# Flamingo gated attention with soft mixture of experts: the front rebuilt around an f32 product

### Which function is being tuned?

```python
xq = quant_dequant_act_1x128(layernorm(x))      # fp8 e4m3 in blocks of 1 x 128, scaled back to f32
wq = quant_dequant_weight_128x128(ctx_2048)     # fp8 e4m3 in blocks of 128 x 128
x  = x + tanh(g_xattn) * einsum('emk,enk->emn', xq, wq)

x_ln = layernorm(layernorm(x)) * gamma + beta
x_n, mu_n = l2norm(x_ln) * scale, l2norm(mu, 0)
logits   = einsum('bnd,des->bnes', x_n, mu_n)
dispatch = softmax(logits, axis=1)              # over the tokens
combine  = softmax(logits over all slots)
slot_in  = einsum('bnd,bnes->besd', x_ln, dispatch)
h        = gelu(einsum('besd,edh->besh', slot_in, W1) + b1)
slot_out = einsum('besh,ehd->besd', h, W2) + b2
x = x + tanh(g_ffn) * einsum('bsd,bns->bnd', slot_out, combine)
```

### Which lines change?

- The host lays `x` and `ctx` out by partition; `x` tile 0 is loaded first, the weights in two transfers instead of four, the three scalars in one, gamma and beta in one.
- The weights and the tokens are both scaled back to f32 after the rounding (`weights_back`, `tokens_back`, `scale_back`); the split of the weights into two f32r parts is gone. The product of a tile is four f32 matmuls summed in one bank, and there is one gate for each tile.
- VectorE does all of the rounding (`round_rows`) and all statistics of x. GpSimd keeps the roots, the low parts of W1 and mu, and the sums; ScalarE no longer takes statistics.
- The order of work on every engine up to the loop over the experts is a new one; the tile 3 turn of x comes ahead of the tile 2 turn of u. The warm-up matmuls are f32, 128 columns wide, and wait for nothing.

```diff
-        PRODUCT_BANKS = [bank["slots0"], bank["z"], bank["acc1"]]
+        PRODUCT_BANKS = [bank["slots0"], bank["z"]]
...
-            wT_hi, wT_lo = sb1("wT_hi", [P, KD, N], F32R), sb1("wT_lo", [P, KD, N], F32R)
-            xT = sb1("xT", [P, 2, KD, P], F32R)
+            w_rows = sb1("w_rows", [P, KD, N])
+            xT = sb1("xT", [P, 2, KD, P])
+            magic = sb1("magic", [P, 2, D])
             x_rest = sb1("x_rest", [P, NT - OT, D])
-            magic = sb1("magic", [P, NT, D])
-            rows = sb1("rows", [P, NT + 1, D])
-            gam, bet = sb1("gam", [P, D]), sb1("bet", [P, D])
...
-        TURNS = [("x", 0), ("x", 1), ("u", 0), ("x", 2), ("u", 1), ("u", 2), ("x", 3), ("u", 3)]
+        TURNS = [("x", 0), ("x", 1), ("u", 0), ("x", 2), ("u", 1), ("x", 3), ("u", 2), ("u", 3)]
+        ROUNDED = [4, 0, 1, 2, 3, 5, 6, 7]
...
-        def make_magic(engine, eng, n):
-            engine.wait_ge(q_step_done[n], 1)
-            m = magic[:, n % NT, :]
-            eng.tensor_scalar(m, m, 2.0 ** -6, 1.5 * 2.0 ** 20, ALU.max, ALU.mult).then_inc(q_step_done[n], 1)
-        def add_magic(engine, eng, n):
-            engine.wait_ge(q_step_done[n], 2)
-            a = row(n)
-            eng.tensor_tensor(a, a, magic[:, n % NT, :], ALU.add).then_inc(q_added[n], 1)
-        def take_magic(engine, eng, n):
-            engine.wait_ge(q_added[n], 1)
-            a = row(n)
-            eng.tensor_tensor(a, a, magic[:, n % NT, :], ALU.subtract).then_inc(q_rounded[n], 1)
+        def scale_back(engine, eng, t):
+            engine.wait_ge(q_rounded[NT + t], 1)
+            scaled_blocks(eng, NT + t, dequant).then_inc(x_hat_done[t], 1)
...
-            for t in range(NT):
-                sp.dma_start(rows[:, t, :], ctx_w[t * P:(t + 1) * P, :]).then_inc(ctx_in[t], 16)
-            sp.dma_start(x_tile(0), x[0:P, :]).then_inc(x_in[0], 16)
-            for dst, src in ((gx, g_xattn), (gf, g_ffn), (sc_in, scale)):
-                sp.dma_start(dst[:, :], src.partition_broadcast(P)).then_inc(consts_in, 16)
-            for t in range(1, NT):
-                sp.dma_start(x_tile(t), x[t * P:(t + 1) * P, :]).then_inc(x_in[t], 16)
+            sp.dma_start(x_tile(0), x[:, 0:D]).then_inc(x_in[0], 16)
+            for i in range(2):
+                pair = slice(i * KD // 2, (i + 1) * KD // 2)
+                sp.dma_start(w_rows[:, pair, :], ctx_w[:, pair, :]).then_inc(ctx_in[i], 16)
+            sp.dma_start(x_tile(1), x[:, D:2 * D]).then_inc(x_in[1], 16)
+            sp.dma_start(x_rest[:, :, :], x[:, OT * D:].rearrange("p (t d) -> p t d", d=D)).then_inc(x_in[2], 16)
             load_w1(0)
-            for dst, src in ((gam, gamma), (bet, beta)):
-                sp.dma_start(dst[:, :], src.partition_broadcast(P)).then_inc(gains_in, 16)
+            sp.dma_start(gains_bc[:, :, :].rearrange("p a d -> p (a d)"), gains.partition_broadcast(P)).then_inc(gains_in, 16)
...
-            for n in range(NT, 2 * NT):
-                sp.wait_ge(q_rounded[n], 1)
             load_w2(0)
             load_w2(1)
-            sp.wait_ge(turned, len(TURNS))
-            sp.wait_ge(squares_done, NT)
...
             root(0, 0, x_var_done, x_rstd_done)
             scale_rows(pool, nc.gpsimd, 1)
-            add_magic(pool, nc.gpsimd, 0)
-            x_mean(1)
-            take_magic(pool, nc.gpsimd, 0)
-            x_mean(2)
-            x_root(1)
-            take_magic(pool, nc.gpsimd, 1)
-            add_magic(pool, nc.gpsimd, 2)
-            add_magic(pool, nc.gpsimd, 4)
-            x_root(2)
-            take_magic(pool, nc.gpsimd, 2)
-            add_magic(pool, nc.gpsimd, 3)
-            take_magic(pool, nc.gpsimd, 3)
+            root(0, 1, x_var_done, x_rstd_done)
             low_w1(pool, nc.gpsimd, 0, 0)
-            add_magic(pool, nc.gpsimd, 5)
-            x_mean(3)
+            low_w1(pool, nc.gpsimd, 0, 1)
+            root(1, 0, var_done, rstd_done)
+            low_w1(pool, nc.gpsimd, 0, 2)
+            low_w1(pool, nc.gpsimd, 0, 3)
+            root(0, 2, x_var_done, x_rstd_done)
             low_w1(pool, nc.gpsimd, 1, 0)
-            take_magic(pool, nc.gpsimd, 5)
-            low_w1(pool, nc.gpsimd, 0, 2)
-            root(1, 0, var_done, rstd_done)
-            low_w1(pool, nc.gpsimd, 0, 1)
-            low_w1(pool, nc.gpsimd, 0, 3)
             low_w1(pool, nc.gpsimd, 1, 1)
+            root(1, 1, var_done, rstd_done)
             low_w1(pool, nc.gpsimd, 1, 2)
+            low_w1(pool, nc.gpsimd, 1, 3)
+            low_w1(pool, nc.gpsimd, 2, 0)
             low_w1(pool, nc.gpsimd, 2, 1)
-            x_root(3)
+            low_w1(pool, nc.gpsimd, 2, 2)
             low_w1(pool, nc.gpsimd, 2, 3)
-            root(1, 1, var_done, rstd_done)
-            low_w1(pool, nc.gpsimd, 2, 2)
-            low_w1(pool, nc.gpsimd, 2, 0)
-            scale_rows(pool, nc.gpsimd, 7)
-            add_magic(pool, nc.gpsimd, 7)
+            root(0, 3, x_var_done, x_rstd_done)
+            root(1, 2, var_done, rstd_done)
+            low_mu(pool, nc.gpsimd, 0, 0)
             low_mu(pool, nc.gpsimd, 0, 1)
-            root(1, 2, var_done, rstd_done)
-            take_magic(pool, nc.gpsimd, 7)
+            root(1, 3, var_done, rstd_done)
             sum_squares(0)
             inverse_length(0)
-            low_mu(pool, nc.gpsimd, 0, 0)
-            root(1, 3, var_done, rstd_done)
             inverse_length(1)
             inverse_length(2)
+            low_mu(pool, nc.gpsimd, 0, 3)
+            low_mu(pool, nc.gpsimd, 0, 2)
             inverse_length(3)
-            low_mu(pool, nc.gpsimd, 0, 3)
             mu_root(0)
-            low_mu(pool, nc.gpsimd, 0, 2)
             sum_squares(1)
...
+            def tokens_back(t):
+                act.wait_ge(q_rounded[NT + t], 1)
+                for kb in range(KD):
+                    a = row(NT + t)[:, kb * P:(kb + 1) * P]
+                    ins = nc.scalar.activation(a, a, ACT.Copy, scale=dequant[:, NT + t, kb:kb + 1])
+                ins.then_inc(x_hat_done[t], 1)
...
+            tanh_gains()
             scale_blocks(0)
             scale_blocks(2)
-            sum_x(1)
-            sum_x(2)
+            keep("x", 0)
             scale_blocks(3)
-            spread_x(1)
-            scale_blocks(4)
-            keep_weights(0)
-            spread_x(2)
-            keep_weights(1)
+            weights_back(0)
+            weights_back(1)
+            weights_back(2)
             high_w1(0, 0)
-            tanh_gains()
+            weights_back(3)
             scale_blocks(5)
-            keep_weights(2)
-            keep("x", 0)
+            high_w1(0, 1)
+            high_w1(0, 2)
+            high_w1(0, 3)
+            tokens_back(1)
             high_w1(1, 0)
-            keep_weights(3)
-            sum_x(3)
+            keep("x", 1)
+            keep("u", 0)
+            high_w1(1, 1)
+            high_w1(1, 2)
+            high_w1(1, 3)
             scale_blocks(6)
-            high_w1(0, 1)
-            spread_x(3)
-            high_w1(0, 2)
-            high_w1(1, 1)
+            split_y(0, 0)
+            squares(0)
+            tokens_back(2)
+            high_w1(2, 0)
+            keep("x", 2)
+            high_w1(2, 1)
+            split_y(0, 1)
+            high_w1(2, 2)
+            high_w1(2, 3)
+            split_y(0, 2)
+            keep("u", 1)
+            scale_blocks(7)
+            squares(1)
+            split_y(1, 0)
+            tokens_back(3)
             square_mu(0, 0)
-            keep("x", 1)
-            high_w1(0, 3)
-            high_w1(1, 2)
-            keep("u", 0)
-            high_w1(2, 0)
-            high_mu(0, 0)
-            high_w1(2, 1)
-            high_w1(2, 2)
-            high_w1(1, 3)
-            squares(0)
-            keep("x", 2)
-            high_w1(2, 3)
-            split_y(0, 0)
-            split_y(0, 1)
-            keep("u", 1)
-            split_y(0, 2)
+            keep("x", 3)
+            split_y(1, 1)
             square_mu(0, 1)
-            high_mu(0, 1)
             square_mu(0, 2)
-            split_y(1, 0)
+            split_y(1, 2)
             keep("u", 2)
             square_mu(0, 3)
+            squares(2)
+            high_mu(0, 0)
+            split_y(2, 0)
+            high_mu(0, 1)
             high_mu(0, 2)
-            keep("x", 3)
-            squares(1)
-            split_y(1, 1)
-            squares(2)
+            split_y(2, 1)
             high_mu(0, 3)
-            split_y(1, 2)
-            split_y(2, 0)
+            keep("u", 3)
             squares(3)
-            split_y(2, 1)
             split_y(2, 2)
-            keep("u", 3)
             keep_lengths()
             split_y(3, 0)
             split_y(3, 1)
...
+            def x_norm(t):
+                dve.wait_ge(x_rstd_done, t + 1)
+                nc.vector.tensor_scalar(row(NT + t), x_tile(t), stat[:, 0, t, 6:7], rstd[:, 0, t:t + 1], ALU.subtract, ALU.mult).then_inc(x_normed[t], 1)
...
-            def mask_exponents(n):
```

(259 more changed lines are left out.)

41 lines of the change are left out of this document (13 added, 28 removed).

### Where does the old version spend its time?

How to read it: one execution, slowest core, us unless ns; L and a number is a source line. 1 busy time by engine, 2 the same in 40 slices (tenths; PEclk the granted TensorE clock), 3 DMA queues, 4 the chain that set the end, 5 groups by cost and what they waited for, 6 DMA issues and landing times.

```text
span 215.9 us, 2675 instructions; the slowest of 8 cores (211.6 to 215.9 us)
## 1 busy us (share of the span) xinstructions
PE 173.7 (80%) x857; PEld 141.4 (65%) x857; DVE 150.7 (70%) x290; ACT 101.5 (47%) x218; POOL 115.6 (54%) x122
## 2 busy tenths in 40 slices
PE   0010663689798997999979999799999899999993
PEld 0000441466686885788868887688888688879782
DVE  2388999999998677344997976764618756669522
ACT  2059469039143624126737767132594323855320
POOL 1049797279765957101946687703289223333770
PEclk9999996599999998899997999999999999999998
DMA  6889800000002000082051005511010211110312
GB/s 159 237 288 370 296 11 2 0 0 0 3 2 85 12 0 9 0 296 93 0 190 58 0 0 137 215 39 49 2 52 0 97 49 52 50 49 3 94 52 97
DMA packets 6237, 16.98 MB, mean 79 GB/s; under 512 B 1088, under 2 KB 1088, under 8 KB 5200
## 3 DMA queue, kind: packets, MB, share of 16 engines
q1 hardware_dynamic: 6224, 16.81, 24.0%
HBM read 16.29 MB, written 0.52 MB: 78 GB/s over the span
## 4 chain that ended last, share of the span: by engine, by line
PE 45%; DVE 25%; ACT 13%; issue 8%; DMA 4%; POOL 3%; SPq 1%; ACTq 0%; DVEq 0%; POOLq 0%
PE bank_logits L1027 16%; PE bank_acc L1027 12%; DVE wT_lo L765 4%; DMA x_own<-x 4%; DVE wts_lo L302 3%; PE bank_turn L1027 3%; PE bank_slots L1147 2%; ACT rows L516 2%; ACT mu_squares L572 2%; PE bank_turn L1132 2%; PE bank_acc L1089 2%; ACT wts_hi L559 2%; DVE wts_hi L840 2%; PE bank_z L1027 2%; DVE rows L823 2%
## 5 line engine op out<-in xcount | busy, mean ns | idle before, releaser
L430 POOL TENSOR_SCALAR w_hi<-w_raw 128x512 fp32r<-128x512 f32 x16 | 10.7, 668 | 36.4 <-PE bank_acc L1027 36.3
L1027 PE MATMUL bank_logits<-uT_hi,wts_hi 128*128 128x512 f32 x56 | 23.2, 414 | 2.8 <-DVE wts_lo L302 2.8
L1027 PE MATMUL bank_logits<-uT_hi,wts_lo 128*128 128x512 f32 x56 | 22.7, 405 | 0.0
L1027 PE MATMUL bank_logits<-uT_lo,wts_hi 128*128 128x512 f32 x56 | 22.5, 401 | 0.0
L432 POOL TENSOR_TENSOR w_lo<-w_raw,w_hi 128x512 fp32r<-128x512 f32 x16 | 21.1, 1320 | 1.3
L416 POOL TENSOR_TENSOR mu_squares<-mu_squares 128x1024 f32<-128x1024 f32 x4 | 9.6, 2404 | 21.5 <-ACT mu_squares L572 21.5
L296 POOL TENSOR_TENSOR wts_lo<-wts_raw,wts_hi 128x512 fp32r<-128x512 f32 x15 | 20.2, 1360 | 1.1 <-ACT wts_hi L559 1.1
L602 ACT ACTIVATE e_hi<-bank_turn 128x512 fp32r<-128x512 f32 x16 | 9.5, 591 | 22.8 <-PE bank_turn L1132 22.8
L1089 PE MATMUL bank_acc<-wT_hi 128*128 128x512 f32 x28 | 10.2, 528 | 10.8 <-ACT wT_hi L532 10.8
L559 ACT ACTIVATE wts_hi<-wts_raw 128x512 fp32r<-128x512 f32 x32 | 18.3, 619 | 0.0
L789 DVE TENSOR_TENSOR l_scaled<-bank_logits,inv_bc 128x512 f32<-128x512 f32 x14 | 9.6, 687 | 11.3 <-PE bank_logits L1027 11.3
(11 more groups left out here) (193 smaller groups left out, 532.8 us busy)
## 6 DMA issues: line engine op xcount, KB each, us to landing
wts_raw<-w SPq DMA_DIRECT2D x4, 1024.0 KB, 11.2
wts_raw<-mu SPq DMA_DIRECT2D x4, 1024.0 KB, 8.4
w_raw<-w SPq DMA_DIRECT2D x16, 256.0 KB, 2.6
rows<-ctx_w SPq DMA_DIRECT2D x4, 256.0 KB, 4.0
b_bc<-b SPq DMA_DIRECT2D x4, 256.0 KB, 11.8
x_own<-x SPq DMA_DIRECT2D x2, 256.0 KB, 7.4
x_rest<-x SPq DMA_DIRECT2D x2, 256.0 KB, 7.1
out<-x_own SPq DMA_DIRECT2D x2, 256.0 KB, 2.1
```

The source lines that it names most:

```text
L430: nc.gpsimd.tensor_scalar(w2_hi[:, e % W2_SLOTS, :], w2_raw[:, e % 2, :], 1.0, 1.0, ALU.mult, ALU.mult).then_inc(w2_hi_done, 1)
L1027: ins = nc.tensor.matmul(dst, a, c, start=start and n == 0, stop=stop and n == len(passes) - 1, skip_group_check=not check)
```

### How long did it take before?

| what | value |
|---|---|
| median of 3 runs | 216.99 us (215.91 to 217.83) |
| the profiled execution | 217.73 us, span of its slowest core 215.9 us |
| spans of the 8 cores | 211.6 to 215.9 us |
| busy share of the span | PE 80%, DVE 70%, ACT 47%, POOL 54% |
| busy in 0 to 10 us | DVE 2.65, ACT 1.28, PE 0.37 us |
| busy in 20 to 30 us | DVE 9.77, ACT 4.86, POOL 8.62, PE 6.07 us |
| busy in 30 to 40 us | DVE 9.93, ACT 8.17, POOL 8.22, PE 2.93 us |
| busy in 50 to 60 us | DVE 9.76, ACT 4.77, POOL 8.17, PE 8.91 us |
| busy in 70 to 80 us | DVE 6.64, ACT 4.31, POOL 7.13, PE 10.00 us |
| granted clock of TensorE | 1.00 to 30 us, 0.69 in 30 to 40, 0.80 in 40 to 50, 1.00 to 80 us |

### What was expected?

VectorE was taken to bound the first 85 us; the last root 11 us earlier, minus 7.1 us more on GpSimd, left about 4 us: 217.0 - 4 = 213 us. Predicted 212.8 us, range 207.0 to 217.5.

### What happened to the run time?

New time over old: 1.125, so slower.

The kernel became slower: 243.62 us (243.30 to 245.09, 4 runs) against 216.75 us (215.91 to 217.83, 4 runs), a ratio of 1.125, 95% interval 1.118 to 1.132. The prediction was 212.8 us, in a range of 207.0 to 217.5.

A forecast was written before the change was run, and what follows sets the result against it.

The forecast's parts named there:

- The net on VectorE is about 7 us less work: VectorE in the front: 10.7 and 9 us removed; 8.2, about 3 and 1.4 us added; net about 7 us less.
- An f32 product takes 3.6 us for a tile: TensorE, product of a tile: estimated 0.9 us per f32 matmul in a row, 3.6 us for a tile; early on it waits anyway.
- x arrives first, about 3 us of work moves into the wait for the weights: Start of the front: x arrives first, so about 3 us of work moves into the wait for the weights.
- Tile 0's first projection at about 37 us, from 49.74: Front, walking the new order: tile 0's first projection estimated at about 37 us, from 49.74.
- The last root of the second normalisation at about 67.5 us, from 78.55: End of the front: last root of the second normalisation estimated at about 67.5 us, from 78.55, 11 us earlier.
- 7.1 us more on GpSimd behind the last root: GpSimd, last root to last inverse length: sum of squares, one more inverse length, two low parts of mu add 7.1 us.
- Everything behind the front just shifts: Rest of the kernel: everything behind the front only shifts, by the remaining gain of about 4 us.
- The strongest way to the other side: VectorE waits on GpSimd's W1 low parts, steps 1 us longer, root at 74 us, kernel 220 us; chance of slower 0.13.

### Why was the prediction wrong?

The main cause of the 26.9 us is the new order of work in the engines' fixed queues, not the cost of any new operation. With three groups of operations moved in the orders, and every operation kept, the kernel took 221.99 us, 1.021 times the kernel before (1.016 to 1.026) instead of 1.125, and the loop over the experts began at 103.8 us instead of 123.9 (98.1 before). The three moves: ScalarE's high parts of the third W1 group ahead of tile 2's scaling; tile 3's first normalisation and rounding ahead of VectorE's low part of tile 1's second turn; GpSimd's sum of squares, last root and inverse lengths ahead of the low parts of mu. (A turn is the transposing of a tile on TensorE, the first ahead of its f32 product, the second ahead of its projections. High and low part are the two f32r parts of an operand: ScalarE makes the high one, VectorE or GpSimd the low one. The front is all up to the loop.)

- **"The net on VectorE is about 7 us less work": right in direction, and it shortened nothing.** VectorE was busy 139.2 us in all after, 150.7 before, 11.6 us less. But it was no longer the limit: it waited 26.5 us in the front for ScalarE's high parts of the second turns, against 0.4 us before. A sum of saved busy time counts only while the engine stays busy.
- **"An f32 product takes 3.6 us for a tile": right.** Eight passes took 3.60 us. With half of each product left out (1.88 us for a tile) the kernel took 239.81 us against 243.62 (ratios 1.098 and 1.125): 4 to 6 us of the loss hang on that price in this order. What it costs in the better order was not measured.
- **"x arrives first, about 3 us of work moves into the wait for the weights": wrong in size.** The first statistics of x began at 8.03 us after, the last maxima of the weights ended at 15.5 us, against 8.8 us before, so the scale of the weights was ready at 17.9 instead of 13.2 us.
- **"Tile 0's first projection at about 37 us, from 49.74": right in direction, wrong in size.** It came at 44.98 us, 4.8 us earlier than before and not 12.7.
- **"The last root of the second normalisation at about 67.5 us, from 78.55": the step that failed.** It came at 98.78 us, 31 us later than forecast and 20 us later than before. The forecast moved the root 11 us earlier and has no term for a wait of one engine on what stands ahead of its partner in the partner's own queue. Here that is a chain. Tile 1's second turn stands behind tile 0's third projection on TensorE; that projection needs the low parts of the third W1 group from GpSimd; their high parts stand on ScalarE behind tile 2's tokens. On VectorE tile 3's first statistics stand behind the low part of that same turn. So VectorE sat idle 13.6 us with tile 3's data in memory; then TensorE 8.1 us at tile 3's turn with two projections ready; then VectorE 11.2 us for the turn behind these. The root itself stood 3.3 us behind a low part of mu on GpSimd. Moving only tile 3's first part ahead gave 233.73 us (9.9 us back); moving only the high parts of the third group gave 240.21 us (3.4 us back); both together, with GpSimd's inverse lengths put ahead of the low parts of mu, gave 221.99 us (21.6 us back). The last of the three moves was not run alone; in the traces the stretch from VectorE's step beside the last root (times gamma, tile 3) to the loop fell from 28.5 us to 20.8 with all three, and was still 29.0 with only tile 3's move.
- **"7.1 us more on GpSimd behind the last root": right as a sum of work, and a loss that another order takes away.** From its start to the end of the last inverse length 10.5 us passed, against 3.9 before and 11.0 forecast. In the reordered kernels the sum of squares and the inverse lengths go ahead of the low parts of mu.
- **"Everything behind the front just shifts": right.** First to last scaling of logits: 94.2 us in both.
- **The strongest way to the other side, 220 us by slower VectorE steps beside GpSimd,** named an effect that exists: the last step behind the root took 2.76 us instead of 0.75 beside GpSimd, and others 1.6 instead of 0.7. It is not the main one, as the reordered kernel still shows it in tile 2's rounding (2.85 us) and took 221.99 us; and the chance of a slower kernel was put at 0.13.
- **The clock added to it.** After TensorE had waited 5 us, the twelve matmuls of tile 0's third projection (from 61.01 us) were 0.43 us apart and took 5.3 us, at a granted clock of 0.50 to 0.53, the lower of the two levels (1.2 and 2.4 GHz); it had been 1.00 to 55.5 us, and was 0.50 from 56 us, after TensorE had idled 2.05 us ahead of tile 2's turn and then again. Tile 1's third projection, at 86.7 us and the higher level, took 2.9 us. Over the whole kernel TensorE's busy time rose from 173.7 to 186.1 us; the reordered kernel of 221.99 us, with the same operations, has 179.1, so some 7 us of matmul time came with the waits. How much of the end time is the clock's own was not separated.

What stays open: the last 5.7 us of the front (103.8 against 98.1 us). By the traces 4.6 of them lie ahead of the last root (83.12 against 78.55 us). The scale of the weights, 4.7 us later, the dearer product and the slowed rounding all lie there, and no run splits them in the reordered kernel.

### What carries over to other kernels?

When the order of several engines is rewritten, check each wait both ways: not only that what it waits for is produced in time, but what stands ahead of the producer in the producer's own queue, and which ready work stands behind the waiter. Two engines whose busy stretches alternate in the table of windows, with long single waits between them, show such a cycle; moving the ready work ahead adds no operation and here gave back 21.6 of 26.9 us. Each move has to be walked through in the same way: a root moved ahead of GpSimd's low parts held them by waiting 4.87 us for VectorE, and low parts moved into VectorE's rounding slowed it and cost 2.3 us. Put nothing that is ready behind something that needs three other engines.

### What did the runs show of the hardware?

- VectorE's `tensor_tensor` with both inputs in SBUF, 128x512 in f32, took 0.69 us with GpSimd idle and 1.63 us while GpSimd took low parts from SBUF, and a `tensor_scalar` 1.40 instead of 0.43 us. A gate, with one input in PSUM, kept 0.74 us at 44.75 us in the changed kernel, and the statistics of a tile, with one input, 0.68 us at 42.04 us, both while GpSimd was at work. The Trainium skill ("SBUF — State Buffer", section "SBUF: two separate sides") says that VectorE and GpSimd share a pair of ports under an exclusive lock, which a VectorE operation takes part in when it runs in a 2-port performance mode, or when it has two SBUF inputs and the GpSimd operation reads SBUF. The trace agrees for the operations with two SBUF inputs and for those with one input in PSUM; in which mode the slowed `tensor_scalar` ran, no run here shows. The delay was 0.94 us beside low parts of 1.3 to 1.5 us each, and 2.0 us beside the sum of the squares of 2.35 us (the last step behind the root, 2.76 us at 99.43 us in the changed kernel, 0.75 us in the reordered one). Spreading GpSimd's low parts into VectorE's rounding of the weights, to shorten a wait, lost 2.3 us (224.28 against 221.99 us).
- A long wait of TensorE cost twice: behind waits of 4.99 and 8.08 us in the changed kernel its next matmuls were 0.43 us apart, at a granted clock of 0.50, instead of 0.23, and projections of twelve took 5.3 and 5.1 us instead of 2.9. Behind a wait of 2.17 us (at 50.15 us) they were 0.23 us apart.
